# First pair's projections written out ahead of the pipeline, later weights loaded behind its stacks

## Chip, cores and metric

One core of one Trainium2 chip. The metric is device time in microseconds (us) of one execution, the median of several runs. Engines: PE is TensorE, DVE is VectorE, ACT is ScalarE, POOL is GpSimd, SP is SyncE, which here issues every DMA on one queue.

## What is computed

A gated block over 64 sequences of 128 tokens with 256 channels: windowed cross attention with 16 heads of 16, whose result is scaled by tanh of a gate and added to x; then a mixture of 8 experts, two per token, added in the same way.

```python
x = x + tanh(g_xattn) * attn(layernorm(x), ctx, ctx, wq, bq, wk, bk, wv, bv, wo, bo)
h = layernorm(x)
probs = softmax(h @ gate_w.T)                       # 8 experts, the best 2 of each token
mixed = sum over top 2 of prob * silu(h @ expert_w[e].T + expert_b[e])
x = x + tanh(g_ffn) * (mixed @ combine_w.T)
```

## The kernel before

**Pairs and steps.** Two sequences form a pair; there are 32 pairs. The pipeline has six stages and 37 steps: in step i the pairs i, i-1, ..., i-5 are each in one stage. Every engine runs its own list `step(i, r)`, written out by hand, and waits on semaphores. TensorE's list also has `turn(...)`, which waits until the last user of a PSUM bank has read it.

**Stage 0** of a pair: context and x are loaded; TensorE transposes the context (`transpose_context`), ScalarE takes its high part (`context_hi`), VectorE the low part (`context_lo`); TensorE projects the keys (`keys`); ScalarE adds the bias (`keys_out`, L869); POOL splits k into three bf16 parts (`first_keys`, `rest_keys`); SP copies the parts into the stack KS with six DMAs (`stack_keys`, L382). For the queries x is normalised first (`statistics_1` on VectorE, `deviation_1` on POOL, `norm_1` on ScalarE, L792), then the same way follows (`transpose_xn`, `xn_hi`, `xn_lo`, `queries`, `queries_out`, `first_queries`, `rest_queries`, `stack_queries`). `values` projects the values. C_T, X_T, KEYS and QUERIES are all bank 3, so they follow each other.

**Stages 1 and 2** of a pair: scores (L466), row maxima on VectorE (L1087), the maxima turned into rows and copied into two rows of QS by SP (`stack_maxima`, L400), transposed scores (L482), exponentials, masks on POOL (`mask`, L1323), product with the values (L498), output projection. Stages 3 to 5: router, experts, combination.

**Weights.** `prepare` transposes a weight on TensorE (L518); ScalarE rounds the high part, VectorE subtracts for the low part (`low_part`, L1007). WK, WQ and WV (EARLY) are prepared before step 0. The rest is prepared between steps 1 and 2, in `prepare_late` of TensorE, ScalarE and VectorE: WO, WC, the router's gate, the eight experts, and at the end the product of the value bias with WO (L593). Four banks take turns.

**The shift.** The normalised input of the experts has a constant 1 in its last channel. Therefore from every row of an expert's weights its last column is subtracted (`minus_last`, L1026), and the bias takes that column's place. The same is done to the gate, without a bias. Before, VectorE does it between step 0 and step 1 (`shift_gate`, `shift_experts`).

**SP's order at the start:** constants, WK, context, x, WQ, WV, four bias columns, gates, two biases, eight experts, WO, WC, gate, eight expert biases in columns; then the steps: the stacks of keys of pair 0, context and x of pair 1, the stacks of queries of pair 0, its maxima, and so on.

Of the kernel before, what the change touches and what calls it, by code (L numbers as in the profile page):

```python
# [5 lines left out]
P = 128  # L6
# [16 lines left out]
def flamingo_block(  # L23
# [51 lines left out]
    with ExitStack() as ctx:  # L75
# [11 lines left out]
        eb_col = sb("eb_col", [P, NE, KC])  # L87
# [90 lines left out]
        ROW_BANK = [3, 3]  # L178
        EARLY_BANK = [0, 1, 2]
# [28 lines left out]
        ew_biased = sem("ew_biased")  # L208
        bias_multiplied = sem("bias_multiplied")
# [105 lines left out]
        N_SECOND = 16 * 6  # L315
# [5 lines left out]
        def _(sp):  # L321
# [8 lines left out]

            sp.dma_start(cst[:], consts).then_inc(ld_consts, 16)
            load_weights(WK)
            sp.dma_start(c_in[:], c_pairs[0]).then_inc(c_loaded, 16)
            sp.dma_start(x_in[:], x_pairs[0]).then_inc(x_loaded, 16)
            load_weights(WQ)
            load_weights(WV)
            for col, b in ((bk_col, L0_xattn_bk), (bq_col, L0_xattn_bq)):
                for a in range(KC):
                    sp.dma_start(col[:, a:a + 1], b[a * P:(a + 1) * P].rearrange("(h d) -> d h", d=HD),
                                 allow_slow_non_contiguous=True).then_inc(ld_second, 16)  # L340
# [7 lines left out]
            for e in range(NE):  # L348
                sp.dma_start(w_nat[:, 6 + e], L0_ffn_expert_w[e].rearrange("(a p) c -> p a c", p=P)
                             ).then_inc(ld_experts, 16)  # L350
            load_weights(WO)
            load_weights(WC)
            sp.wait_ge(w_cleared, 1)
            sp.dma_start(w_nat[0:NE, 5, 0, :], L0_ffn_gate_w).then_inc(ld_gate, 16)
            for e in range(NE):
                sp.dma_start(eb_col[:, e, :], L0_ffn_expert_b[e].rearrange("(a p) -> p a", p=P),
                             allow_slow_non_contiguous=True).then_inc(ld_rest, 16)
# [69 lines left out]
        def _(pe):  # L427
# [94 lines left out]
            for n, m in enumerate(EARLY):  # L522
# [15 lines left out]
            def transpose_context(p):  # L538
                pe.wait_ge(c_loaded, 16 * p + 16)
                transpose4(banks[C_T], c_in, ct_done)  # L540

            def keys(p):
# [3 lines left out]
                project_T(banks[KEYS], WK, cT_hi, cT_lo, k_done)  # L546
# [7 lines left out]
            def transpose_xn(p):  # L554
                pe.wait_ge(xn_ready, p + 1)
                transpose4(banks[X_T], xn, xt_done)

            def queries(p):
# [3 lines left out]
                project_T(banks[QUERIES], WQ, xT_hi, xT_lo, q_done)  # L562
# [34 lines left out]
            def prepare_late():  # L597
# [3 lines left out]
                pe.wait_ge(ew_biased, 1)  # L601
                pe.wait_ge(consts_ready, 2)
                pe.wait_ge(max_ready, 3)
                for n in range(N_LATE):
                    if n >= N_PREP:
# [7 lines left out]
            def step(i, r):  # L613
# [12 lines left out]
                if on[0]:  # L626
# [30 lines left out]
                if on[0]:  # L657
# [37 lines left out]
                if on[0]:  # L695
# [17 lines left out]
                if on[0]:  # L713
# [50 lines left out]

            step(0, 0)
# [8 lines left out]
        def _(act):  # L774
# [4 lines left out]
            def prepare_early():  # L779
                act.wait_ge(gates_ready, 1)  # L780
                for n, m in enumerate(EARLY):
                    act.wait_ge(w_transposed, n + 1)
                    g = scale_of[m]
                    nc.scalar.activation(w_hi[:, m], banks[EARLY_BANK[n]][:, :].rearrange("p (k c) -> p k c", k=KC),
                                         ACT.Copy, scale=gates[:, g:g + 1]).then_inc(w_hi_ready, 1)
# [50 lines left out]
            def context_hi(p):  # L836
# [3 lines left out]
                hi_of(banks[C_T], cT_hi, cTh_ready)  # L840

            def xn_hi(p):
                act.wait_ge(xt_done, p + 1)
                wait(act, q_done, p)
                hi_of(banks[X_T], xT_hi, xTh_ready)
# [17 lines left out]
            def keys_out(p):  # L863
                act.wait_ge(k_done, p + 1)
                if isinstance(p, int) and p == 0:
                    act.wait_ge(consts_ready, 2)
                wait(act, k_split, 4 * p)
                for k in range(KC):
                    last = nc.scalar.activation(k32[:, k, :], banks[KEYS][:, k * 256:(k + 1) * 256], ACT.Identity,  # L869
# [3 lines left out]
            def queries_out(p):  # L873
                act.wait_ge(q_done, p + 1)
                wait(act, q_split, 4 * p)
                for k in range(KC):
                    last = nc.scalar.activation(q32[:, k, :], banks[QUERIES][:, k * 256:(k + 1) * 256], ACT.Identity,
# [31 lines left out]
            def step(i, r):  # L909
# [7 lines left out]
                if on[0]:  # L917
# [7 lines left out]
                if on[0]:  # L925
# [6 lines left out]
                if on[0]:  # L932
# [8 lines left out]
                if on[0]:  # L941
# [8 lines left out]
                if on[0]:  # L950
# [24 lines left out]
            prepare_early()  # L975
# [7 lines left out]
        def _(dve):  # L983
# [12 lines left out]
            v.memset(vz[:], 0.0)  # L996
            v.memset(one_z[:], 0.0)
            v.memset(KS[0][PARTS:P], 1.0)
            v.memset(KS[1][PARTS:P], 1.0).then_inc(pads_set, 1)
# [11 lines left out]
            def prepare_early():  # L1011
                for n, m in enumerate(EARLY):
                    dve.wait_ge(w_hi_ready, n + 1)
                    low_part(banks[EARLY_BANK[n]], m, w_lo_ready)
# [5 lines left out]
                v.tensor_scalar(bq_col[:], bq_col[:], SCALE, None, ALU.mult)  # L1020
                dve.wait_ge(gates_ready, 2)
                v.tensor_scalar(bo_row[:], bo_row[:], gates[:, 1:2], None, ALU.mult).then_inc(consts_ready, 2)

            def minus_last(rows):

# [389 lines left out]
```

## Time and profile before

| | |
|---|---|
| median of 3 runs | 1068.67 us (1068.15 to 1069.1) |
| the profiled execution | 1066.81 us, span 1065.1 us |
| busy | PE 994.8 us (93%), ACT 887.9 (83%), DVE 854.8 (80%), POOL 577.7 (54%) |
| chain that ended last | PE 48%, ACT 34%, issue 9%, DVE 5% |

The span is from the first to the last instruction of one execution; durations of single instructions come from it. The busy shares are means over the whole span. The start is different: in the first 40 us TensorE is busy for about a third, and it is there that the change lies.

### The profile page before, as it was taken

What the parts mean: (1) busy time and instruction counts of PE and PEld (TensorE: products, weight loads), DVE (VectorE), ACT (ScalarE), POOL (GpSimd) and SP (SyncE); (2) the same over time, 40 slices, a digit from 0 to 9 for tenths busy, and PEclk for the clock granted to TensorE, in tenths of its full rate; (3) what the DMA queues carried; (4) which work ended last, traced back from release to release, by engine and by line L of the source; (5) the groups of instructions that cost most, each with busy time, mean ns of one, the idle gap of its engine ahead of it and who ended that gap; (6) DMA issues with size and microseconds to landing.
All of it is one profiled execution on the core that took longest, in us unless ns stands there. A gap on an engine that the chain in (4) does not pass through costs nothing.

```text
span 1065.1 us, 31485 instructions
## 1 busy us (share of the span) xinstructions
PE 994.8 (93%) x10558; PEld 822.7 (77%) x10558; DVE 854.8 (80%) x3539; ACT 887.9 (83%) x1647; POOL 577.7 (54%) x1029
## 2 busy tenths in 40 slices
PE   4486999999999999999999999999999999999976
PEld 3365888888888888888888888888888888888755
DVE  6565888888888888888888888888888888888864
ACT  2153988888899888888998888889988888898876
POOL 2355655665565556655655566556655665655310
PEclk9598999999999999999999999999999999999998
DMA  6556555453455654544565545345555444454000
GB/s 166 79 87 90 91 101 98 78 85 70 81 96 102 101 94 83 77 75 81 98 101 101 95 81 77 73 81 100 101 101 95 80 76 76 80 101 81 22 11 20
DMA packets 101552, 90.18 MB, mean 85 GB/s; under 512 B 15880, under 2 KB 101392, under 8 KB 101392
## 3 DMA queue, kind: packets, MB, share of 16 engines
q1 hardware_dynamic: 101392, 88.18, 47.5%
q8 instruction: 85, 1.39, 0.7%
q14 instruction: 75, 0.61, 0.2%
HBM read 28.89 MB, written 8.39 MB: 35 GB/s over the span
## 4 chain that ended last, share of the span: by engine, by line
PE 48%; ACT 34%; issue 9%; DVE 5%; DMA 2%; SPq 2%; POOL 1%; ACTq 0%; DVEq 0%; POOLq 0%
PE bank L510 20%; PE bank L452 9%; ACT L907 7%; ACT L904 6%; ACT eT_own L799 6%; PE bank L443 5%; ACT xn L792 4%; ACT bank L824 4%; PE bank L434 4%; PE bank L482 2%; PE bank L466 2%; PE bank L498 2%; PE bank L572 2%; DVE x2T_lo L989 2%; ACT k L869 2%
## 5 line engine op out<-in xcount | busy, mean ns | idle before, releaser
L1087 DVE CUSTOM_DVE_ANT_0 unused<-bank,cst 128x128 f32<-128x128 f32 x1024 | 228.2, 286 | 25.9 <-PE bank L466 25.0
L510 PE MATMUL bank<-ew_hi,x2T_hi 128*128 128x512 f32 x512 | 211.1, 412 | 3.5 <-DVE mix L1115 3.5
L510 PE MATMUL bank<-ew_lo,x2T_hi 128*128 128x512 f32 x512 | 202.6, 396 | 0.0
L510 PE MATMUL bank<-ew_hi,x2T_lo 128*128 128x512 f32 x512 | 202.6, 396 | 0.0
L1115 DVE SCALAR_TENSOR_TENSOR mix<-bank,w_tok,mix 128x256 f32<-128x256 f32 x448 | 186.5, 475 | 19.3 <-ACT bank L824 19.3
L907 ACT ACT_TABLE_LOAD x128 | 164.2, 1283 | 2.2
L904 ACT ACT_TABLE_LOAD x128 | 164.2, 1283 | 2.2
L824 ACT ACTIVATE bank<-bank 128x512 f32<-128x512 f32 x256 | 148.7, 582 | 1.7 <-PE bank L510 0.9
L1096 DVE RECIPROCAL inv_sum<-bank 128x256 f32<-128x256 f32 x64 | 111.1, 1736 | 8.2 <-PE bank L498 8.1
L510 PEld LDWEIGHTS bank<-ew_hi,x2T_lo 128*128 128x128 f32 x512 | 96.4, 188 | 23.2
L510 PEld LDWEIGHTS bank<-ew_hi,x2T_hi 128*128 128x128 f32 x512 | 96.7, 189 | 20.2 <-DVE mix L1115 5.1
L510 PEld LDWEIGHTS bank<-ew_lo,x2T_hi 128*128 128x128 f32 x512 | 96.9, 189 | 14.9
L1323 POOL TENSOR_SCALAR_AFFINE_SELECT w_nat<-w_nat 128x512 f32<-128x512 f32 x96 | 59.3, 635 | 78.0 <-ACT w_nat L799 78.0
L1323 POOL TENSOR_SCALAR_AFFINE_SELECT eT_own<-eT_own 128x512 f32<-128x512 f32 x160 | 97.1, 635 | 6.4 <-ACT eT_own L799 6.0
L799 ACT ACTIVATE eT_own<-bank 128x512 f32<-128x512 f32 x160 | 88.2, 597 | 12.9 <-PE bank L482 12.9
L466 PE MATMUL bank<-KS,QS 96*128 96x128 bf16 x1024 | 86.7, 223 | 9.1 <-DMA QS<-q_part 6.1
L482 PE MATMUL bank<-QS,KS 98*128 98x128 bf16 x1024 | 80.5, 222 | 8.0 <-DMA QS<-max_row 6.3
L1087 DVE DVE_READ_ACCUMULATOR2_ANT neg_max<- 128x1 f32 x1024 | 85.0, 83 | 0.1
L466 PEld LDWEIGHTS bank<-KS,QS 96*128 96x128 bf16 x1024 | 61.6, 99 | 29.8 <-issue 15.5
L482 PEld LDWEIGHTS bank<-QS,KS 98*128 98x128 bf16 x1024 | 58.6, 99 | 33.6 <-issue 29.3
L1263 POOL TENSOR_SCALAR ve<-mv 128x2 f32<-128x2 f32 x64 | 12.2, 191 | 123.8 <-DVE mv L1071 123.7
L1339 POOL TENSOR_TENSOR cmp_eq<-cmp_eq,cst 128x128 f32<-128x128 f32 x32 | 13.2, 412 | 109.2 <-DVE cmp_eq L1182 109.2
(143 smaller groups left out, 2439.9 us busy)
## 6 DMA issues: line engine op xcount, KB each, us to landing
KS<-k_part SPq DMA_DIRECT2D x192, 128.0 KB, 4.5
QS<-q_part SPq DMA_DIRECT2D x192, 128.0 KB, 4.6
c_in<-in_ctx_dram SPq DMA_DIRECT2D x32, 256.0 KB, 5.4
x_in<-in_x_dram SPq DMA_DIRECT2D x32, 256.0 KB, 5.6
x_res<-in_x_dram SPq DMA_DIRECT2D x32, 256.0 KB, 5.3
out_dram<-y SPq DMA_DIRECT2D x32, 256.0 KB, 2.3
w_nat<-in_L_ffn_expert_w_dram SPq DMA_DIRECT2D x8, 256.0 KB, 5.3
QS<-max_row SPq DMA_DIRECT2D x128, 4.0 KB, 1.8
```

Source lines behind the costliest of these rows:

```text
L452: last = mm(bank[:, s * 256:(s + 1) * 256], l, r, start=n == 0, stop=n == len(terms) - 1)
L466: last = mm(bank[:, g * P:(g + 1) * P], QS[b][0:PARTS, h, s, :], KS[b][0:PARTS, h, s, :], start=u not in MASK_PE, stop=u not in MASK_PE or ...
L482: last = mm(bank[:, g * P:(g + 1) * P], KS[b][0:PARTS + 2, h, s, :], QS[b][0:PARTS + 2, h, s, :], start=True, stop=True)
L510: last = mm(bank[:, :], l, r, start=n == 0, stop=n == len(terms) - 1)
L799: nc.scalar.activation(eT[u], banks[T_BANK[u]][:, :].rearrange("p (g t) -> p g t", g=4), ACT.Exp).then_inc(exp_ready, 1)
L824: nc.scalar.activation(unit, unit, ACT.Silu).then_inc(silu_ready, 1)
L904: nc.scalar.activation(table[:, k:k + 1], table[:, 0:1], ACT.Silu)
L907: nc.scalar.activation(table[:, k:k + 1], table[:, 0:1], ACT.Exp)
L1087: last = v.tensor_tensor_reduce(unused[:, u % 2, g, :], bank[:, g * P:(g + 1) * P], causal, -1.0, 3.4e38, ALU.add, ALU.min, accum_out=neg_ ...
L1096: v.reciprocal(inv_sum[:], bank[:, 1]).then_inc(inv_ready, 1)
L1115: ins = v.scalar_tensor_tensor(out=mix[:, s, :], in0=term, scalar=w, in1=mix[:, s, :], op0=ALU.mult, op1=ALU.add)
L1323: g.affine_select(eT[u], eT[u], pattern=[[0, 4], [1, P]], compare_op=ALU.is_ge, fill=0.0, base=0, channel_multiplier=-1).then_inc(masked, 1)
```

## The change

The stage 0 of pair 0 is taken out of the step lists of all engines and written out ahead of them, with banks of its own (3, 4, 5, 6 in place of 3 four times). Only `values(0)` stays in step 0. The x load goes first on SP, and the key and query bias columns are loaded ahead of WV. Expert, output, combine and gate weights are loaded behind the query stacks of pair 0. The expert biases come in one load as 16 rows and are transposed by TensorE. The shift goes from VectorE, between steps 0 and 1, to POOL, between steps 1 and 2 (SHIFT_STEP = 2). VectorE's memsets of KS and the other constants go behind pair 0's first stage.

```diff
+        C_T0, X_T0, KEYS0, QUERIES0 = 3, 4, 5, 6
+        SHIFT_STEP = 2
...
         @block.sync
+            sp.dma_start(x_in[:], x_pairs[0]).then_inc(x_loaded, 16)
             sp.dma_start(cst[:], consts).then_inc(ld_consts, 16)
             load_weights(WK)
             sp.dma_start(c_in[:], c_pairs[0]).then_inc(c_loaded, 16)
-            sp.dma_start(x_in[:], x_pairs[0]).then_inc(x_loaded, 16)
             load_weights(WQ)
-            load_weights(WV)
...
+            load_weights(WV)
...
-            for e in range(NE):
-                sp.dma_start(w_nat[:, 6 + e], ...).then_inc(ld_experts, 16)
-            load_weights(WO)
-            load_weights(WC)
-            sp.wait_ge(w_cleared, 1)
-            sp.dma_start(w_nat[0:NE, 5, 0, :], L0_ffn_gate_w).then_inc(ld_gate, 16)
-            for e in range(NE):
-                sp.dma_start(eb_col[:, e, :], ..., allow_slow_non_contiguous=True).then_inc(ld_rest, 16)
+            def load_late():
+                sp.wait_ge(w_cleared, 1)
+                sp.dma_start(w_nat[0:NE, 5, 0, :], L0_ffn_gate_w).then_inc(ld_gate, 16)
+                load_weights(WO)
+                load_weights(WC)
+                sp.dma_start(eb_rows[:], L0_ffn_expert_b.rearrange("e (a p) -> (e a) p", p=P)).then_inc(ld_rest, 16)
+                for e in range(NE):
+                    sp.dma_start(w_nat[:, 6 + e], ...).then_inc(ld_experts, 16)
...
                 stack(QS[b], q_part, (0, 0, 0, 1, 1, 2), q_stacked)
+                if p == 0:
+                    load_late()
...
         @block.tensor
             def prepare_late():
...
                 pe.wait_ge(gate_shifted, 2)
-                pe.wait_ge(ew_biased, 1)
                 pe.wait_ge(consts_ready, 2)
+                pe.wait_ge(ld_rest, 16)
                 pe.wait_ge(max_ready, 3)
+                nc.tensor.transpose(banks[PREP_BANK[len(LATE)]][:, 0:2 * NE], eb_rows[:], ...).then_inc(eb_transposed, 1)
                 for n in range(N_LATE):
+                    if n == len(LATE):
+                        pe.wait_ge(ew_biased, 1)
...
+            prepare_first(0)
+            transpose_context(0)
+            prepare_first(1)
+            transpose_xn(0)
+            keys(0)
+            prepare_first(2)
+            queries(0)
+            pe.wait_ge(k32_ready, 1)
+            pe.wait_ge(q32_ready, 1)
             step(0, 0)
...
         @block.scalar
-            prepare_early()
+            act.wait_ge(gates_ready, 1)
+            high_part(0)
+            context_hi(0)
+            norm_1(0)
+            high_part(1)
+            xn_hi(0)
+            keys_out(0)
+            high_part(2)
+            queries_out(0)
+            residual_gates()
...
         @block.vector
-            v.memset(vz[:], 0.0)
-            v.memset(KS[0][PARTS:P], 1.0)
-            v.memset(KS[1][PARTS:P], 1.0).then_inc(pads_set, 1)
...
+            def prepare_late():
                 dve.wait_ge(ew_shifted, 1)
-                v.tensor_copy(w_nat[:, 6:6 + NE, :, C - 1], eb_col[:]).then_inc(ew_biased, 1)
+                dve.wait_ge(eb_transposed, 1)
+                v.tensor_copy(w_nat[:, 6:6 + NE, :, C - 1], <bank of eb>).then_inc(ew_biased, 1)
...
-            prepare_early()
-            step(0, 0)
-            shift_gate()
-            shift_experts()
-            for i in range(1, LATE_STEP):
+            statistics_1(0)
+            v.memset(vz[:], 0.0)
+            low_first(0)
+            context_lo(0)
+            low_first(1)
+            scale_query_bias()
+            xn_lo(0)
+            low_first(2)
+            v.memset(KS[0][PARTS:P], 1.0)
+            constants()
+            for i in range(0, LATE_STEP):
                 step(i, i)
             prepare_late()
...
         @block.gpsimd
+            def minus_last(rows):
+                return g.tensor_scalar(rows[:, 0:C - 1], rows[:, 0:C - 1], rows[:, C - 1:C], None, ALU.subtract)
...
+            deviation_1(0)
+            first_keys(0)
+            rest_keys(0)
+            first_queries(0)
+            rest_queries(0)
+            for i in range(SHIFT_STEP):
+                step(i, i)
+            shift_gate()
+            shift_experts()
+            run_steps(pool, step, SHIFT_STEP)
```

`constants` on VectorE memsets KS[1], waits for the biases, and makes the constant tiles; every stage-0 call in the step lists now has the condition `p[0] > 0`, `values` excepted. `first(p, bank, bank_of_first)` picks pair 0's own bank.

## Rows read from the trace of the kernel before

**Rows 1.** Stretch, length, busy PE, PEld, DVE, ACT, POOL (x), clock, DMA share, GB/s.

```profile
140.00:160.00 20.00, 20.00 (x197) 16.82 (x197) 17.05 (x51) 19.76 (x35) 11.68 (x24) 1.00 0.78 132
```

**Rows 2.** Chain of waits: start and length in us, what.

```profile
16.55 2.91 PE bank L443 x12
...
33.18 7.83 DMA QS<-q_part
...
63.29 1.93 PE bank L593 x8
```

**Rows 3.** Timeline, first stage: start, length in us, engine, line [idle, releaser].

```profile
5.11 1.09 PE L518 MATMUL bank<-cst,w_nat 128*128 128x128 f32 x4 [5.11 <-DMA w_nat<-in_L_xattn_wk_dram]
...
6.28 1.28 ACT L784 ACT_TABLE_LOAD   x1 [6.28 <-PE bank L518]
...
7.85 3.47 DVE L999 MEMSET KS<- 32x4096 bf16 x1 [0.80 <-issue]
...
9.39 0.69 ACT L784 ACTIVATE w_hi<-bank,gates 128x512 fp32r<-128x512 f32 x1 [1.12 <-PE bank L518]
...
12.36 0.58 ACT L777 ACTIVATE cT_hi<-bank 128x512 fp32r<-128x512 f32 x1
13.85 0.36 DVE L1017 COPY mix<-bv_col 128x128 f32<-128x128 f32 x2 [0.37 <-DMA bo_row<-in_L_xattn_bo_dram]
...
17.55 1.09 ACT L792 ACTIVATE xn<-x_in,rs 128x256 f32<-128x256 f32 x2 [4.61 <-POOL rs L1268]
```

**Rows 4.** Timeline: SyncE's stack issues, and the first transposed scores.

```profile
24.46 3.91 SPq L382 DMA_DIRECT2D KS<-k_part  x6
...
48.23 1.21 SPq L400 DMA_DIRECT2D QS<-max_row  x2
...
53.53 0.91 PE L482 MATMUL bank<-QS,KS 98*128 98x128 bf16 x8
```

**Rows 5.** Stretches of 2 us, columns as in rows 1: late loads, then stacks.

```profile
16.00:18.00 2.00, 1.45 (x7) 1.49 (x8) 0.40 (x1) 0.46 (x1) 1.29 (x4) 1.00 1.10 349
...
30.00:32.00 2.00, 0.00 (x0) 0.00 (x0) 1.29 (x6) 0.00 (x0) 0.00 (x0) 0.56 1.14 122
```

**Rows 6.** Timeline, end of step 1 and the late preparation.

```profile
56.36 0.62 PE L482 MATMUL bank<-QS,KS 98*128 98x128 bf16 x8
...
58.49 1.41 DVE L1007 SCALAR_TENSOR_TENSOR w_lo<-bank,gates,w_hi 128x512 fp32r<-128x512 f32 x2 [6.12 <-ACT w_hi L814]
58.60 1.82 POOL L1323 TENSOR_SCALAR_AFFINE_SELECT w_nat<-w_nat 128x512 f32<-128x512 f32 x3
...
59.95 5.01 DVE L1058 TENSOR_TENSOR ew_lo<-bank,ew_hi 128x512 fp32r<-128x512 f32 x8
...
60.37 0.64 POOL L1323 TENSOR_SCALAR_AFFINE_SELECT eT_own<-eT_own 128x512 f32<-128x512 f32 x1
...
65.78 0.61 PE L482 MATMUL bank<-QS,KS 98*128 98x128 bf16 x8 [0.56 <-issue]
```

**Rows 7.** POOL's groups by form: busy us, mean ns of one, idle before.

```profile
L1291 POOL TENSOR_SCALAR x_kept<-x 128x512 f32<-128x512 f32 x32 | 20.3, 634 | 12.2 <-issue 12.1
L1342 POOL TENSOR_TENSOR cmp_gt<-cmp_gt,cmp_eq 128x128 f32<-128x128 f32 x32 | 14.7, 459 | 2.5
...
L1259 POOL TENSOR_SCALAR max_part<-neg_max 128x16 bf16<-128x16 f32 x64 | 13.0, 204 | 67.5 <-DVE neg_max L1087 66.1 <-issue 0.3
```

**Rows 8.** Groups by form until 66 us: VectorE's shift.

```profile
L1026 DVE TENSOR_SCALAR w_nat<-w_nat 128x255 f32<-128x255 f32 x16 | 7.7, 552 | 0.7 <-DMA eb_col<-in_L_ffn_expert_b_dram 0.7
```

**Rows 9.** Stretches of 2 us around TensorE's wait before 92 us.

```profile
90.00:92.00 2.00, 0.00 (x0) 0.00 (x0) 0.75 (x2) 0.00 (x0) 0.00 (x0) 0.50 1.18 165
...
96.00:98.00 2.00, 2.00 (x34) 1.46 (x34) 0.00 (x0) 0.60 (x1) 0.00 (x0) 0.50 0.01 1
```

**Rows 10.** Timeline: POOL's small memsets at the start.

```profile
0.33 0.10 POOL L1394 MEMSET const-float32-1.0<- 128x1 f32 x1
0.36 0.10 POOL L1394 MEMSET const-bfloat16-1.0<- 128x1 bf16 x1
```

More of the change, by code:

```diff
@@ L864, in keys_out @@
                 act.wait_ge(k_done, p + 1)
-                if isinstance(p, int) and p == 0:
-                    act.wait_ge(consts_ready, 2)
+                if p == 0:
+                    act.wait_ge(ld_cols, 64)
                 wait(act, k_split, 4 * p)
                 for k in range(KC):
-                    last = nc.scalar.activation(k32[:, k, :], banks[KEYS][:, k * 256:(k + 1) * 256], ACT.Identity,
+                    last = nc.scalar.activation(k32[:, k, :], first(p, KEYS, KEYS0)[:, k * 256:(k + 1) * 256], ACT.Identity,
                                                 bias=bk_col[:, k:k + 1])
@@ L874, in queries_out @@
                 act.wait_ge(q_done, p + 1)
+                if p == 0:
+                    act.wait_ge(consts_ready, 1)
                 wait(act, q_split, 4 * p)
                 for k in range(KC):
-                    last = nc.scalar.activation(q32[:, k, :], banks[QUERIES][:, k * 256:(k + 1) * 256], ACT.Identity,
+                    last = nc.scalar.activation(q32[:, k, :], first(p, QUERIES, QUERIES0)[:, k * 256:(k + 1) * 256], ACT.Identity,
                                                 bias=bq_col[:, k:k + 1])
@@ L916, in step @@
                     exps(p[2], 5)
-                if on[0]:
+                if on[0] and p[0] > 0:
                     context_hi(p[0])
@@ L924, in step @@
                     silu(p[4], 6)
-                if on[0]:
+                if on[0] and p[0] > 0:
                     norm_1(p[0])
@@ L931, in step @@
                     fetch_exp(3)
-                if on[0]:
+                if on[0] and p[0] > 0:
                     keys_out(p[0])
@@ L940, in step @@
                     logits_out(p[3])
-                if on[0]:
+                if on[0] and p[0] > 0:
                     xn_hi(p[0])
@@ L949, in step @@
                     silu(p[3], 0)
-                if on[0]:
+                if on[0] and p[0] > 0:
                     queries_out(p[0])
@@ L1009, in low_part, with low_first, scale_query_bias, constants @@
                                        op0=ALU.mult, op1=ALU.subtract).then_inc(ready, 1)
[L1011 to L1014, printed above, removed]
+            def low_first(n):
+                dve.wait_ge(w_hi_ready, n + 1)
+                low_part(banks[EARLY_BANK[n]], EARLY[n], w_lo_ready)
+            def scale_query_bias():
+                dve.wait_ge(ld_cols, 64)
+                v.tensor_scalar(bq_col[:], bq_col[:], SCALE, None, ALU.mult).then_inc(consts_ready, 1)
+            def constants():
+                v.memset(KS[1][PARTS:P], 1.0)
                 dve.wait_ge(ld_second, N_SECOND)
@@ L1202, in step @@
                     normalise(p[2], 0)
-                if on[0]:
+                if on[0] and p[0] > 0:
                     context_lo(p[0])
@@ L1216, in step @@
                     row_max(p[1], 5)
-                if on[0]:
+                if on[0] and p[0] > 0:
                     xn_lo(p[0])
@@ L1256, in _, with shift_gate, shift_experts @@
             g.memset(half_neg[:], -0.5)
+            def minus_last(rows):
+                return g.tensor_scalar(rows[:, 0:C - 1], rows[:, 0:C - 1], rows[:, C - 1:C], None, ALU.subtract)
+            def shift_gate():
+                wait_alone(pool, ld_gate, 16)
+                minus_last(w_nat[0:NE, 5, 0, :]).then_inc(gate_shifted, 1)
+                pool.wait_ge(gate_shifted, 1)
+                g.memset(w_nat[0:NE, 5, 0, C - 1:C], 0.0).then_inc(gate_shifted, 1)
+            def shift_experts():
+                wait_alone(pool, ld_experts, 16 * NE)
+                for e in range(NE):
+                    for a in range(KC):
+                        last = minus_last(w_nat[:, 6 + e, a, :])
+                last.then_inc(ew_shifted, 1)
             def round_to(dst, src):
@@ L1345, in step @@
                 p, on = stages(i)
-                if on[0]:
+                if on[0] and p[0] > 0:
                     deviation_1(p[0])
```

90 lines of the change are left out of this document (40 added, 50 removed).

## Prediction

> **What bounds the kernel now.** I read the stretches of 20 us first. From 140 us on TensorE works through whole stretches [rows 1], and nothing of the change touches that steady part, so its worth is read from one number: how much earlier or later step 2 begins, the first step after all weights are ready. Everything behind it hangs on it: the chain of waits runs from the late preparation into step 2 and on without a release from anything older. Then I followed the chain and the timeline of the first 66 us. It has three parts.
>
> The first stage. Keys are projected from 16.55 to 19.46 us [rows 2]. They come so late because VectorE first spends 3.47 us on each of two KS memsets [rows 3] and then waits until 13.85 us for the bias row `bo_row` [rows 3], before it gets to the statistics and the low part of the context. The key stacks are issued from 24.46 us [rows 4], and the last query stack lands at 41.0 us [rows 2], after which the first scores start. Between them the DMA engines do not pause (share 1.14 at 122 GB/s, [rows 5]), so from the first key issue to the first scores it is 16.55 us of queue.
>
> Step 1's first scores follow that landing, and its last transposed scores end at 57.0 us [rows 6].
>
> The late preparation: VectorE's low parts begin at 58.49 us with WO and WC, go on with the experts from 59.95 us, and step 2 begins at 65.78 us [rows 6]. That is 7.29 us from the first low part to step 2. The subtraction of the last column ("shift") is long done then: by the kernel's order VectorE makes it behind step 0, 16 instructions in 7.7 us [rows 8], while TensorE waits for the stacks.
>
> **First stage, removed and moved.** The x load now goes first on SP: one issue (3.91 us for six, 0.65 us) and 256 KB (0.75 us at 349 GB/s, [rows 5]) ahead of the constants and WK. TensorE's first transposes ended at 6.2 us [rows 3]; I put them at 6.9 us. From there the chain is ScalarE's: table load 1.28, high part of WK 0.69, high part of the context 0.58, norm 1.09 [rows 3], with 0.2 us of hand-overs 10.7 us. Then four transposes of xn (1.09 at the low clock, the price of [rows 3]) and the keys (2.91), end 14.7 us instead of 19.46. VectorE's shares (statistics, two low parts) lie beside this: the two KS memsets and the constants are moved behind them. **Gain 4.7 us.** From the end of the keys to the first key issue it was 5.0 us, all POOL and ScalarE, and stays so: 19.7 us. The transposes of WV (1.09) and the queries (2.91) now follow the keys, so q is out about when POOL has split k, where POOL waited for it before. SP still issues keys, c, x, queries. The 16.55 us of queue behind the first issue stay; first scores at 36.3 us. Bounds: 3.5 us (loads 1.2 us later) to 6 us (keys at the full clock). An unknown: the KS memsets now run while POOL splits k and q. No row has such a pair; at worst POOL loses both, 6.9 us, at best nothing. Nearest are POOL's masks beside VectorE's expert low parts, which took their usual 0.6 us [rows 6], so I take nothing and leave the rest to the upper end.
>
> **Loads.** The eight expert loads, WO, WC, gate and one bias load are now issued behind the first query stacks, 12 issues of 0.65 us, about 29 to 36 us, and the eight bias loads in 4-byte pieces go. They are 2.6 MB, 7.5 us at the rate of [rows 5], behind the query stacks in the queue: landed at about 44 us. Behind them on SP and in the queue stand the maxima of pair 0: issued at 48.23 us before [rows 4], so at 43.5 us now. TensorE reaches the transposed scores at 53.53 us [rows 4], now 48.8 us. The load is hidden with about 3 us to spare; without that cover each us of it counts once.
>
> **The shift moves to POOL.** This decides the case. POOL gets to it only behind step 1, that is behind its four masks of pair 0, which ended at 61.0 us [rows 6] and end at 56.3 us now. No row has a POOL subtraction with a column as its scalar. Nearest is the one-input copy x1_kept, 634 ns for 512 elements, and 204 ns for 16 [rows 7]: on that line 255 elements take 0.41 us. Bounds: 0.36 us, since masks, three of which have 1.82 us of busy time, start 0.59 us apart [rows 6], and 0.69 us, for a two-input add costs 459 ns with 128 elements [rows 7] and the one-input line, taken twice as steep, adds 0.22 us for 127 more. I take 0.41, as it reads one tile. Gate shift 0.41, memset 0.1, two waits 0.2: 57.0 us. Sixteen instructions: 6.6 us, 63.6 us. VectorE waits for this with WO's, WC's and the gate's low parts queued behind it, copies the bias column (0.2 us) and begins its low parts at **63.8 us, where it began at 58.49**: 5.3 us late. So the early stage's 4.7 us is more than eaten: the shift, free before, stands on the path for 7 us and behind POOL's masks besides.
>
> **The clock.** TensorE is done with step 1 at 52.3 us and then waits for the gate shift (57.0), transposes three weights and waits again until 63.8 us. From 90 to 92 us TensorE also waits, and the granted clock is 0.50, 1.2 GHz in place of 2.4; from 96 to 98 us, up to six us into the work that follows, it is 0.50 still [rows 9]. At the high level VectorE sets the pace, 0.63 us an expert (5.01 for eight, [rows 6]). At the low level four transposes cost 1.0 us or more [rows 3], TensorE sets the pace, and the bias product of 1.93 us [rows 2] doubles. All at the low level: 8 x 1.0, 3.9, addition 0.5: step 2 at 76.2 us, 10.4 late. All at the high level: 63.8 + 7.3 = 71.1, 5.3 late. With six us at the low level, as from 92 to 98 us: six experts to 69.8, the other two on TensorE to 70.7, bias product to 72.6, addition to 73.1: **7.3 us late.** I take that.
>
> The Trainium skill speaks against this change too: "TensorE: Matmul & The Clock Gate", section "HAM oscillation — how this bites in real kernels", says that waits between bursts of matmuls send the array back to the low clock, and that each burst then starts cold. The row of 90 to 92 us agrees; by the rule alone all of the late preparation would be at the low level.
>
> **Rivals.** (1) POOL's subtraction is dear, 0.69 us: 16 x 0.28 = 4.5 us more, 11.8 us late, 1080.5. For it: the scalar is read from the tile. Against: the one-input rows. Dearer yet: POOL needs twice VectorE's 0.48 us (7.7 us for 16, [rows 8]): 15.4 us, 8.8 more, 1084.8; the one-input row is against that too. The Trainium skill, "GPSIMD Engine Reference", section "4.1 Engine selection", has a rule that points this way: elementwise work belongs on VectorE, as GpSimd is about half as fast with two inputs, though near it with one. (2) The other side: POOL's sixteen independent subtractions overlap, as its small memsets do that start 0.03 us apart though each takes 0.10 [rows 10]. It decides at POOL, from 0.08 us apiece: 1.3 us instead of 6.6, VectorE begins at 58.5, no loss, and at 0.03 apiece 0.8 us earlier; with the upper bound of the stage's gain 2.1 us earlier, 1066.6. For it: no waits between them. Against: masks overlap by 0.05 us only. (3) The late loads land later than the maxima need: 3 us to spare are gone if they run at 200 GB/s, half of [rows 5], then step 1 stretches by 3 us: 1079. (4) The delay is taken up later: TensorE stands still before 92 us [rows 9]; if that shrinks by what is lost, 1068.7. Against: the maxima it waits for are themselves released by step 2. (5) The low clock holds through all of the late preparation: 10.4 us late, 1079.1. For it: transposes with waits between them. Against: from 63.8 us on TensorE has work without a pause.
>
> **How the numbers follow.** The profiled execution took 1066.81 us (span 1065.1); it lies 1.86 us under the median of 1068.67. The delay is added to the median: 1068.67 + 7.3 = 1076.0. The forecast has 53 in 100, with its own range from +3.2 (stage gains 6, POOL 0.36, high clock) to +8.5 (stage gains 3.5): 1071.9 to 1077.2. Low clock throughout 12. Dear subtraction 8, dearer yet 2, overlap 10 (faster 6, same 4), late loads 6, taken up later 9 (same 7, faster 2). Range 1069 to 1081: it holds the forecast, the low clock, the dear subtraction and the late loads, 79 in 100, and a little of the delay taken up. Measurements tell 0.2%, 2.1 us. Faster 0.08, within 0.11, slower 0.81.
>
> **What would show it.** Right: first scores near 36 us; POOL's sixteen subtractions behind its fourth mask, at 0.4 us each; VectorE's copy of the bias column behind them, at 63 to 64 us; granted clock 0.50 in the expert transposes; step 2's first transposed scores between 70 and 76 us; the steady part unchanged. Wrong: those scores before 65.8 us, above all if POOL's subtractions take 0.1 us; key stacks issued after 22 us (memsets hold POOL); or step 2 late and the end not.

## The result, and the profile after

| | median of 5 runs | range |
|---|---|---|
| before | 1068.67 us | 1066.85 to 1070.29 |
| after | 1076.74 us | 1076.26 to 1079.56 |

The ratio is 1.0085, with a 95% interval of 1.0065 to 1.0105: slower by 8.1 us. The forecast was 1076.0. The totals lie 0.7 us apart, but that is luck: it is a sum of misses of several us in opposite directions, and one of them, the price of POOL's subtraction, is as large as the whole delay. The rows show them one after the other. The profiled execution took 1079.49 us (span 1077.8), near the slow end of the range; a second profiled execution of the same kernel, shown among the experiments, took 1076.29 us.

Timeline of the changed kernel, first stage (start, length in us, engine, line, operation, count, idle before and its releaser):

```profile
13.97 0.84 ACT L897 ACTIVATE k<-bank,bk_col 128x256 f32<-128x256 f32 x2 [1.97 <-PE bank L455]
...
17.08 3.47 DVE L1276 MEMSET KS<- 32x4096 bf16 x1 [0.91 <-issue]
...
17.69 1.16 POOL L1355 TENSOR_TENSOR k_part<-k,k_part 128x512 bf16<-128x512 f32 x1
...
18.94 3.87 SPq L392 DMA_DIRECT2D KS<-k_part  x6
...
34.72 1.46 PE L478 MATMUL bank<-KS,QS 96*128 96x128 bf16 x12 [5.73 <-DMA QS<-q_part]
```

The first stage does what it was to do, and more. The key bias is added from 13.97 us, right behind the keys, which ended at 19.46 us before [rows 2]; the key stacks are issued from 18.94 us where it was 24.46 [rows 4]; the first scores start at 34.72 us where it was 41.06, right behind the landing of the last query stack both times [rows 2]. That is 6.3 us of gain. VectorE's KS memset from 17.08 us lies across POOL's second part of k: POOL's 1.16 us there are the same as in undisturbed places. So the unknown of the prediction (0 to 6.9 us) came out at nothing.

Timeline of the changed kernel, end of step 1 and the late preparation:

```profile
49.52 0.62 PE L494 MATMUL bank<-QS,KS 98*128 98x128 bf16 x8
...
51.63 1.81 POOL L1372 TENSOR_SCALAR_AFFINE_SELECT w_nat<-w_nat 128x512 f32<-128x512 f32 x3
...
53.39 0.64 POOL L1372 TENSOR_SCALAR_AFFINE_SELECT eT_own<-eT_own 128x512 f32<-128x512 f32 x1
54.02 0.93 POOL L1291 TENSOR_SCALAR w_nat<-w_nat 8x255 f32<-8x255 f32 x1
...
55.13 14.60 POOL L1291 TENSOR_SCALAR w_nat<-w_nat 128x255 f32<-128x255 f32 x16
...
69.77 0.18 DVE L1068 COPY w_nat<-bank 128x16 f32<-128x16 f32 x1 [24.37 <-POOL w_nat L1291]
69.86 1.40 DVE L1043 SCALAR_TENSOR_TENSOR w_lo<-bank,gates,w_hi 128x512 fp32r<-128x512 f32 x2
...
70.01 6.32 PE L530 MATMUL bank<-cst,w_nat 128*128 128x128 f32 x32 [12.12 <-DVE w_nat L1068]
...
78.62 0.61 PE L494 MATMUL bank<-QS,KS 98*128 98x128 bf16 x8 [0.56 <-issue]
```

Step 1 now ends at 50.14 us, 6.8 us ahead of before [rows 6], so the maxima of pair 0 were not held by the late loads (the stretch of 40 to 42 us below, with 245 GB/s, is the last that the loads fill; from 42 to 44 us it is 5 GB/s). POOL's fourth mask ends at 54.03 us. Then the gate's subtraction takes 0.93 us for 8 partitions, and the sixteen subtractions of the experts 14.60 us, 0.91 us apiece. VectorE's copy of the bias column is released by them at 69.77 us after 24.37 us of idling, its low parts begin at 69.86 us where they began at 58.49 us before, and step 2 begins at 78.62 us where it was 65.78 [rows 6]: 12.8 us late.

Stretches of 2 us of the changed kernel (stretch, length, then busy time with the count of PE, PEld, DVE, ACT and POOL, then the granted clock, DMA share, GB/s):

```profile
40.00:42.00 2.00, 1.61 (x13) 1.22 (x13) 1.48 (x13) 0.27 (x1) 1.82 (x4) 0.81 0.79 245
...
62.00:64.00 2.00, 0.00 (x0) 0.00 (x0) 0.00 (x0) 0.00 (x0) 2.00 (x3) 0.50 0.00 0
...
72.00:74.00 2.00, 2.00 (x11) 2.00 (x11) 1.74 (x3) 1.48 (x3) 0.00 (x0) 0.50 0.00 0
...
76.00:78.00 2.00, 2.00 (x12) 1.50 (x9) 1.89 (x3) 1.01 (x3) 0.00 (x0) 1.00 0.00 0
```

From 62 to 64 us nobody works but POOL, and TensorE's granted clock is 0.50, 1.2 GHz. It stays at 0.50 in the first experts' transposes (72 to 74 us) and is 1.00 from 76 to 78 us. From the low parts to step 2 it takes 8.76 us, where it was 7.29 us before. The 32 transposes take 6.32 us over all, and in the stretch of 72 to 74 us TensorE is busy throughout and VectorE is not, so in the part at the low clock TensorE sets the pace, as forecast.

### The profile page after: what moved, and what is told of

Its sections match the earlier page's. It is cut to its first block, busy times and chain, and to the rows that moved or that the text cites. A ratio compares the mean times of both kernels' runs of the same rounds, so it can differ in the third digit from the quotient of the medians.

```text
span 1077.8 us, 31482 instructions
## 1 busy us (share of the span) xinstructions
PE 995.8 (92%) x10559; PEld 825.2 (77%) x10559; DVE 848.5 (79%) x3521; ACT 887.2 (82%) x1647; POOL 593.5 (55%) x1047
## 4 chain that ended last, share of the span: by engine, by line
PE 44%; ACT 37%; issue 10%; DVE 4%; POOL 2%; SPq 1%; DMA 1%; ACTq 0%; DVEq 0%; POOLq 0%
PE bank L522 19%; PE bank L464 8%; ACT L937 8%; ACT eT_own L827 6%; ACT L934 6%; PE bank L455 5%; ACT xn L820 5%; ACT bank L852 4%; PE bank L446 3%; PE bank L494 2%; DVE x2T_lo L1028 2%; PE bank L586 2%; ACT k L897 2%; PE bank L478 2%; POOL w_nat L1291 1%
## 5 line engine op out<-in xcount | busy, mean ns | idle before, releaser
L1312 POOL TENSOR_SCALAR ve<-mv 128x2 f32<-128x2 f32 x64 | 12.3, 192 | 116.7 <-DVE mv L1096 116.7
```

## Experiments

**The price of one POOL subtraction.** The first question was why 255 elements cost 0.91 us and not 0.41. In the changed kernel the first expert kept its pair of subtractions, and each of the other seven got a pair of another form (shortened here).

```diff
-                for e in range(NE):
-                    for a in range(KC):
-                        last = minus_last(w_nat[:, 6 + e, a, :])
+                # expert by expert, r = w_nat[:, 6 + e, a, :], n = C - 1:
+                    minus_last(r)
+                    g.tensor_scalar(r[:, 0:n], r[:, 0:n], 0.5, None, ALU.subtract)
+                    g.tensor_scalar(r[:, 0:n], r[:, 0:n], 1.0, 1.0, ALU.mult, ALU.mult)
+                    g.tensor_scalar(r[:, :], r[:, :], half_neg[:, 0:1], None, ALU.subtract)
+                    g.tensor_scalar(r[:, 0:C // 2], r[:, 0:C // 2], r[:, C - 1:C], None, ALU.subtract)
+                    g.tensor_tensor(r[:, 0:n], r[:, 0:n], r[:, C - 1:C].broadcast_to([P, n]), ALU.subtract)
+                    g.tensor_scalar(r[:, 0:n], r[:, 0:n], r[:, C - 1:C], None, ALU.mult)
+                    g.tensor_scalar(r[:, :], r[:, :], 1.0, 1.0, ALU.mult, ALU.mult)
```

> Only the price of POOL's instructions is looked at: the first expert is shifted as in the changed kernel, the other seven experts' pairs of instructions are replaced by other forms, so the weights of seven experts are not the reference's. The prediction's theory: 255 elements cost about 0.41 us in every one-input form, column scalar or constant, and the 0.91 us of the changed kernel comes from something around it. Rival A: the scalar that is a column makes it dear: 0.9 us for 255 elements and about 0.5 for 128 with a column, 0.41 with a constant, whatever the operation (subtract, multiply). Rival B: the odd width makes it dear: 0.9 for 255 with a constant too, 0.41 for 256. The two-input form with the column broadcast: 0.69 by the rows of before.

POOL's groups by form from 50 to 75 us (busy us, mean ns of one):

```profile
L1291 POOL TENSOR_SCALAR w_nat<-w_nat 128x255 f32<-128x255 f32 x2 | 1.9, 954 | 0.0
L1312 POOL TENSOR_SCALAR w_nat<-w_nat,half_neg 128x256 f32<-128x256 f32 x2 | 1.9, 947 | 0.0
...
L1306 POOL TENSOR_SCALAR w_nat<-w_nat 128x255 f32<-128x255 f32 x2 | 1.7, 881 | 0.0
L1315 POOL TENSOR_SCALAR w_nat<-w_nat 128x128 f32<-128x128 f32 x2 | 1.2, 620 | 0.0
L1318 POOL TENSOR_TENSOR w_nat<-w_nat 128x255 f32<-128x255 f32 x2 | 1.2, 628 | 0.0
...
L1309 POOL TENSOR_SCALAR w_nat<-w_nat 128x255 f32<-128x255 f32 x2 | 0.8, 444 | 0.0
```

L1291 is the kernel's own form, 954 ns. A column from another tile with 256 elements (L1312) is the same, so neither the odd length nor reading the scalar from the tile that is written is the cause. A constant in its place (L1306) still costs 881 ns. Half the elements (L1315) cost 620, so the slope is (954 - 620) / 127 = 2.6 ns an element, with 0.28 us on top. Two constant multiplications (L1309) cost 444 ns, near the forecast's line of 0.41, and the subtraction with two whole inputs (L1318) 628 ns. The expected theory fell, and the rival on the column accounts for 73 ns of the price (954 against 881).

The forms still differed in two ways, one operation or two, and subtraction or multiplication. A second set of forms, for the second to the eighth expert, took these apart (in words here, with the lines of the kernel).

```diff
+                    subtract column, mult 1.0    (L1306)
+                    subtract 0.5, mult 1.0       (L1309)
+                    mult 1.0 alone               (L1312)
+                    mult 1.0, mult 1.0           (L1315)
+                    mult 1.0, subtract 0.5       (L1318)
+                    mult 1.0, subtract column    (L1321)
+                    two inputs, subtract         (L1324)
```

> Again only POOL's prices; seven experts' shifts are replaced by other forms, so their weights are not the reference's. The first look showed 0.88 us with a constant and one operation, 0.96 with a column and one operation (multiply as well as subtract), 0.44 with two constant operations. Theory: what makes it dear is that the instruction has one operation only: multiply by 1.0 alone 0.9 us, subtract then multiply 0.42 to 0.5 with a constant and with a column. Rival: the column or the subtraction makes it dear and one operation alone does not: multiply by 1.0 alone 0.44, every form with a subtraction or a column 0.88 or more.

The same view of this kernel (the forms of L1318 and L1321, left out, took 1115 and 1188 ns):

```profile
L1306 POOL TENSOR_SCALAR w_nat<-w_nat 128x255 f32<-128x255 f32 x2 | 2.4, 1200 | 0.0
...
L1309 POOL TENSOR_SCALAR w_nat<-w_nat 128x255 f32<-128x255 f32 x2 | 2.2, 1112 | 0.0
...
L1312 POOL TENSOR_SCALAR w_nat<-w_nat 128x255 f32<-128x255 f32 x2 | 1.7, 884 | 0.0
...
L1315 POOL TENSOR_SCALAR w_nat<-w_nat 128x255 f32<-128x255 f32 x2 | 0.8, 442 | 0.0
...
L1324 POOL TENSOR_TENSOR w_nat<-w_nat 128x255 f32<-128x255 f32 x2 | 1.2, 632 | 0.0
```

Both theories fell. A single operation is not what is dear, as two operations with a subtraction are dearer still (1112 to 1200 ns), and subtraction is not it either, as one multiplication alone costs 884 ns. Only two constant multiplications in one instruction are cheap, and that is the form of both one-input rows that the prediction had [rows 7]: in the kernel before, L1291 (`x_kept`) and L1259 (`max_part`) both multiply by 1.0 and again by 1.0. Why that form is quick stays open.

**Does this price decide the total?** If so, half as many subtractions give back 8 x 0.91 = 7.3 us. In the same set of runs the changed kernel ran once more.

```diff
-                for e in range(NE):
+                for e in range(NE // 2):
                     for a in range(KC):
                         last = minus_last(w_nat[:, 6 + e, a, :])
```

> POOL shifts only the first four of the eight experts; the last column of the other four is not subtracted, so their weights are not the reference's. Theory: POOL's shift stands alone on the path between step 1 and step 2, so eight instructions less of 0.91 us take 7.3 us off: 1069.4 us. Rival: step 2 is late for the low clock or for the loads, and POOL's length is covered: less than 1.5 us off, 1075 us or more.

> The changed kernel unchanged, timed beside the others on the same chip and profiled again. Theory: step 2 begins 11 to 13 us later than before by the profiles, and a second execution differs from the first by up to 3 us in how long TensorE stays at the low clock in step 1 and in the late preparation; median 1076 to 1079 us. Rival: what is lost is not at step 2 but spread over the later steps: step 2 begins at another time by more than 3 us and the end is the same.

Half the shift: 1071.14 us (1069.28 to 1072.91), ratio 1.0031 (1.0019 to 1.0043). The changed kernel again: 1078.40 us (1076.29 to 1079.22), ratio 1.0090 (1.0071 to 1.0109). The difference is 7.3 us, as the theory had it. (In the kernel with half the shift four experts keep their last column unsubtracted.) The second profile of the changed kernel, timeline, first transposed scores of step 2, and the end of TensorE's next long wait:

```profile
77.78 0.61 PE L494 MATMUL bank<-QS,KS 98*128 98x128 bf16 x8 [0.56 <-issue]
...
103.69 1.01 PE L494 MATMUL bank<-QS,KS 98*128 98x128 bf16 x8 [5.73 <-DMA QS<-max_row]
```

They start 12.0 us later than before. The span of this execution is 1074.5 us, 9.4 more than before, so 2.6 us of the delay do not arrive at the end here, while in the first profile 12.7 of 12.8 us do. TensorE's next long wait, for the maxima of a pair, ends 11.5 us late (before it ended at 92.20 us), the first output is stored 10.7 us late (before it was at 147.9 us), and the rest of the difference goes by about 0.04 us a pair after that. Executions of one kernel differ by 3 us. The two profiles of the changed kernel show one difference behind step 2's start: from 86 to 88 us the granted clock is 0.50 in the first and 1.00 in the second. Why it falls in one and not in the other was not found.

A cheaper subtraction on POOL itself tests the price from the other side. The form with two inputs does the same arithmetic.

```diff
-                return g.tensor_scalar(rows[:, 0:C - 1], rows[:, 0:C - 1], rows[:, C - 1:C], None, ALU.subtract)
+                n = rows.shape[0]
+                return g.tensor_tensor(rows[:, 0:C - 1], rows[:, 0:C - 1],
+                                       rows[:, C - 1:C].broadcast_to([n, C - 1]), ALU.subtract)
```

> The changed kernel with POOL's subtraction written as a two-input subtraction with the column broadcast, 0.63 us against 0.95 in the looks at prices, at the same place. Theory: POOL's price counts one for one: 17 x 0.31 = 5.3 us less, 1071 to 1073 us. Rival: the clock and the hand-overs eat it: 1075 us or more.

Timeline of this kernel, POOL:

```profile
53.18 0.60 POOL L1292 TENSOR_TENSOR w_nat<-w_nat 8x255 f32<-8x255 f32 x1
...
53.93 9.15 POOL L1292 TENSOR_TENSOR w_nat<-w_nat 128x255 f32<-128x255 f32 x16
```

Sixteen now take 9.15 us, 5.45 less; low parts begin at 63.20 us, and step 2 at 71.59, 6.2 to 7.0 us ahead of the changed kernel's two profiles. Of that the price gives 5.8 us (5.45, and 0.33 for the gate); 0.6 to 0.8 us are not its doing, as step 1 was through that much earlier in this execution. The time is 1071.61 us (1070.26 to 1074.57), ratio 1.0038 (1.0025 to 1.0050), 5.1 and 6.8 us under the changed kernel's two medians. Within what executions differ by, the price of POOL's shift counts one for one.

**The shift by itself.** The kernel before, with nothing but the shift moved to POOL behind step 1:

```diff
 vector:
-            step(0, 0)
-            shift_gate()
-            shift_experts()
 gpsimd:
-            step(0, 0)
-            run_steps(pool, step, 1)
+            for i in range(2):
+                step(i, i)
+            shift_gate()
+            shift_experts()
+            run_steps(pool, step, 2)
```

> The kernel before with one part of the change alone: the shift leaves VectorE's place between steps 0 and 1 and goes to POOL behind step 1; first stage and loads stay. Theory: POOL's masks end at 61.0 us, gate shift 1.1, sixteen at 0.91 make 76.7 us; in this kernel the whole late preparation waits for that, nine us from TensorE's first transpose to step 2 and 1 to 2 us more at the low clock: step 2 at 86.5 to 88 us instead of 65.8, 1088 to 1091 us. Rival: the shift on POOL is partly covered in the kernel before as TensorE and ScalarE have other work there: 1080 us or less.

1089.80 us (1086.77 to 1090.05), ratio 1.0206 (1.0189 to 1.0223). First transposed scores of step 2, timeline:

```profile
86.16 0.61 PE L482 MATMUL bank<-QS,KS 98*128 98x128 bf16 x8 [0.56 <-issue]
```

They are 20.4 us late. The shift moved by itself costs 21.6 us of the median; whatever else the change does gives back more than half of it. About 2.4 us of that are not POOL's: this kernel keeps TensorE's old wait, so that WO, WC and the gate are transposed behind the shift too, and the low parts begin 2.45 us after VectorE's copy (78.59 against 76.14 us), where the changed kernel needs 0.09.

**The rest of the change by itself.** The changed kernel with the shift back on VectorE, behind its step 1:

```diff
 vector:
             for i in range(0, LATE_STEP):
                 step(i, i)
+            shift_gate()
+            shift_experts()
             prepare_late()
 gpsimd:
-            shift_gate()
-            shift_experts()
             run_steps(pool, step, SHIFT_STEP)
```

> The changed kernel with the shift back on VectorE, but behind step 1, everything else as changed. Theory: POOL's place and price cost what the change loses; VectorE ends step 1 at 45.5 us, needs 0.4 us for the gate and 5.6 to 7.7 us for the sixteen, so its low parts begin at 51.5 to 54 us instead of 69.9, and step 2 at 59 to 63 us: 1062 to 1066 us, faster than before by 3 to 7 us. Rival: the first stage's gain does not reach step 2 whatever engine shifts: 1068 us or more.

1059.53 us (1059.21 to 1060.22), ratio 0.9917 (0.9901 to 0.9933): faster than before by 9.0 us. (The two profiles differ by 7.1 us, spans 1058.0 and 1065.1, as the profiled execution of before lies under its median.) Timeline of this kernel:

```profile
45.95 4.28 DVE L1067 TENSOR_SCALAR w_nat<-w_nat 128x255 f32<-128x255 f32 x16
...
47.97 2.72 POOL L1310 TENSOR_SCALAR q_part<-q 128x512 bf16<-128x512 f32 x1 [1.60 <-ACT q L907]
...
50.07 0.62 PE L494 MATMUL bank<-QS,KS 98*128 98x128 bf16 x8
...
52.26 1.41 DVE L1043 SCALAR_TENSOR_TENSOR w_lo<-bank,gates,w_hi 128x512 fp32r<-128x512 f32 x2 [1.11 <-ACT w_hi L842]
```

VectorE needs 4.28 us for the sixteen, 0.27 us each, where it needed 0.48 before [rows 8], and it is through before the last transposed scores are. The late preparation takes 7.28 us, as it did before. The low parts begin 6.2 us ahead of before. The one loss is POOL's: its split of q takes 2.72 us beside VectorE's run, where such a split takes 0.62 elsewhere, and it ends 0.5 us behind VectorE's last subtraction. The Trainium skill, "SBUF — State Buffer", section "Who interferes with whom", says that VectorE in a two-port mode contends with GpSimd for a port pair that they share, that whoever issues first has it for the whole instruction, and that the other engine then stands still. That POOL stood still until VectorE's run was over agrees with it; no row shows in which mode VectorE was. In the kernel before the two shared otherwise: beside the same sixteen instructions POOL's splits of q took 0.81 and 0.72 us (at 25.75 and 27.96 us), and it was VectorE that was slower, 0.48 us apiece. Why was not tried.

**Covers for the shift.** TensorE, VectorE and POOL wait for the stacks from about 23 to 34 us. If the late loads go ahead of the stacks, the shift can lie there, on either engine.

```diff
 sync, both:
-                if p == 0:
-                    load_late()
...
+            load_late()            # ahead of the steps, behind bo_row
 on POOL:
-        SHIFT_STEP = 2
+        SHIFT_STEP = 1
 on VectorE:
             constants()
+            shift_gate()
+            shift_experts()
             for i in range(0, LATE_STEP):
```

> The changed kernel with the late loads issued ahead of the first stage's stacks (behind the bias row) and the shift still on POOL, but ahead of step 1. Theory: place decides, not the engine: POOL needs 15.6 us from 22.7 to 38.3 us, in the wait for the stacks; the next that needs POOL is the deviation of pair 1, whose result is wanted at 41 us. Step 2 at 59.5 to 62 us, 1060 to 1063 us. Rival: POOL's price is paid wherever the shift stands, or the loads hold back the key stacks: 1068 us or more.

> Late loads issued ahead of the stacks, the shift on VectorE in the wait for the stacks, the rest as changed. Theory: the gain comes from the first stage by hand alone, and loads behind the stacks bring nothing of it, as they were hidden before too: 1059 to 1061.5 us, within 1.5 us of the kernel with VectorE's shift behind step 1. Rival: the loads must be behind the stacks for the gain, since 2.6 MB ahead of the key stacks delay them: 1063 us or more.

On POOL: 1061.43 us (1060.17 to 1062.13), ratio 0.9929 (0.9911 to 0.9947). On VectorE: 1058.62 us (1058.06 to 1059.05), ratio **0.9902** (0.9882 to 0.9922), the lowest median of all, 10.2 us under the kernel before in the same set of runs. So the loads need not stand behind the stacks for the gain: with them ahead the kernel is no slower than with VectorE's shift behind step 1 (the ratios' intervals overlap; the place of the shift differs too). Timeline with the shift on POOL:

```profile
23.53 14.66 POOL L1291 TENSOR_SCALAR w_nat<-w_nat 128x255 f32<-128x255 f32 x16
...
32.32 1.46 PE L478 MATMUL bank<-KS,QS 96*128 96x128 bf16 x12 [4.17 <-DMA QS<-q_part]
...
38.28 0.19 POOL L1312 TENSOR_SCALAR ve<-mv 128x2 f32<-128x2 f32 x1
...
51.39 0.62 PE L494 MATMUL bank<-QS,KS 98*128 98x128 bf16 x8
```

And on VectorE:

```profile
25.82 4.27 DVE L1067 TENSOR_SCALAR w_nat<-w_nat 128x255 f32<-128x255 f32 x16
...
32.51 1.46 PE L478 MATMUL bank<-KS,QS 96*128 96x128 bf16 x12 [3.69 <-DMA QS<-q_part]
...
48.63 0.62 PE L494 MATMUL bank<-QS,KS 98*128 98x128 bf16 x8
```

POOL's 14.66 us do not fit under the wait: pair 1's deviation starts only at 38.28 us, behind them, and step 1's last scores come 2.8 us later than with VectorE's 4.27 us. In both, the first scores come 2.2 to 2.4 us before those of the changed kernel. The queue shows where from. Stretches of 1 us in the query stacks (stretch, length, granted clock, DMA share, GB/s), first the early loads, then the changed kernel:

```profile
29.00:30.00 1.00, 0.50 1.12 187
```

```profile
31.00:32.00 1.00, 0.50 1.13 132
```

With the weights just ahead, the stacks move faster at about the same busy share; from first issue to first scores it is 13.8 us instead of 15.8.

**What the cold clock costs.** While TensorE waits for POOL it was given products whose result nobody reads, to keep its clock up.

```diff
                     if n == len(LATE):
+                        pe.wait_ge(row_ready, 2)
+                        for _ in range(12):          # 22 in the second kernel
+                            mm(banks[3][:, 0:256], ident, cst[:, 0:256], start=True, stop=True)
                         pe.wait_ge(ew_biased, 1)
```

> The changed kernel with 12 additional products of 128x256 on TensorE, into a bank that nobody reads, while it waits for the shift. Theory: the low clock in the expert transposes and the bias product costs about 2.5 us; with the granted clock at 1.00 there, step 2 begins 2 to 3 us earlier than in the changed kernel, 1074 to 1076 us. Rival: VectorE and ScalarE set the pace of the late preparation anyway and the clock costs nothing there: within 1 us of the changed kernel, 1076.5 to 1078.5 us.

With 12 products the time is 1081.33 us (1080.90 to 1081.89), ratio 1.0117 (1.0099 to 1.0134). The products ended at 65.3 us, 5.2 us before POOL did; the clock had risen to 1.00 at about 61 us and was at 0.50 again in the transposes. So this kernel did not make the condition that it was for, and says nothing on the cost. The second one has 22 products.

> As the run with 12 additional products in TensorE's wait, where the granted clock rose to 1.00 but fell again before the experts' transposes; now 22, about 11.3 us, to the end of POOL's shift. Theory: the granted clock stays at 1.00 in the expert transposes, VectorE's low parts to step 2 take 7.3 us as before and not 8.1 to 8.8: 1 to 2.5 us less than the changed kernel, 1075 to 1077 us. Rival: what is won there is lost to the products that run past POOL's end or to the clock's later falls in step 2: 1077 us or more.

The stretch of 72 to 74 us, columns as above in the changed kernel, and the timeline of the late preparation and of TensorE's next long wait:

```profile
72.00:74.00 2.00, 2.00 (x16) 1.70 (x16) 2.00 (x5) 1.94 (x5) 0.00 (x0) 1.00 0.00 0
```

```profile
70.53 1.40 DVE L1046 SCALAR_TENSOR_TENSOR w_lo<-bank,gates,w_hi 128x512 fp32r<-128x512 f32 x2
...
70.68 4.63 PE L530 MATMUL bank<-cst,w_nat 128*128 128x128 f32 x32 [1.06 <-DVE w_nat L1071]
...
77.81 0.61 PE L494 MATMUL bank<-QS,KS 98*128 98x128 bf16 x8 [0.56 <-issue]
...
106.12 1.01 PE L494 MATMUL bank<-QS,KS 98*128 98x128 bf16 x8 [8.12 <-DMA QS<-max_row]
```

Now the clock is 1.00 where it was 0.50, the transposes take 4.63 us instead of 6.32, and from the low parts to step 2 it is 7.28 us, as before. So the cold clock costs 0.85 to 1.5 us there (8.13 and 8.76 us in the two profiles of the changed kernel). The median, 1079.19 us (1077.08 to 1080.18), ratio 1.0104 (1.0089 to 1.0119), is no lower than the changed kernel's for all that. The low parts began 0.7 to 0.9 us later, and that was so before the first of the products (POOL's fourth mask ended at 54.71 us, against 54.03 and 53.83). Step 2 then begins as in the second profile of the changed kernel, but TensorE's next wait for maxima takes 8.12 us where it took 5.73 there, and ends 2.4 us later. With 12 products that wait is 5.45 us; whether the products lengthen it is not shown.

## Why the prediction came out where it did

**Right.** The step that was called decisive is so: the shift, free on VectorE, stands on the path on POOL, behind POOL's masks and ahead of every late low part. With it alone the kernel is 21.6 us slower, with the shift on VectorE the same change is 9.0 us faster than before. The loads behind the stacks are hidden. The memsets of KS do not hold POOL. TensorE waits, its clock falls and stays low for most of the experts' transposes in the first profile and for about half of them in the second; from low parts to step 2 it was 8.1 to 8.8 us, forecast 9.3. The steady part is unchanged: outputs from the second to the last lie 11.8 to 12.8 us behind those of before in the first profile, without a trend; in the second they close up by about 0.04 us a pair. Of the signs that the prediction named, three missed: the price of a subtraction, VectorE's copy at 69.77 us (63 to 64), and step 2, at 77.78 and 78.62 us (70 to 76).

**The step that failed** is "on that line 255 elements take 0.41 us". It is 0.91. The line was drawn through two sizes of one and the same form, two constant multiplications, the only quick form that the two sets of forms found; the subtraction has another. The upper bound, 0.69 (its two terms give 0.68), was below the value too; the nearest was the rival "dearer yet" with 0.96, which had 2 in 100, and its reason (twice VectorE's 0.48) is not what the runs show, as VectorE itself takes 0.27 undisturbed. The rule cited with it, "GPSIMD Engine Reference", section "4.1 Engine selection" of the Trainium skill, points the right way in where the work belongs, but its near parity for one input does not hold for this form: 0.91 us stands against 0.27 to 0.48 on VectorE. Two constant multiplications, 0.44, come nearer to it; no run has that form on VectorE.

**Mis-sized:** the first stage's gain, 4.7 us, upper bound 6; it was 6.3 at the first scores and 6.8 at the end of step 1. The keys were out 0.8 us sooner than reckoned, and the queue from first issue to first scores took 15.8 us instead of 16.55. Two readings behind this term were loose. VectorE's wait for the bias row ended at 13.85 us, but it was 0.37 us long [rows 3]; the time since the second memset had gone into low parts of weights. And the granted clock is 1.00 at the transposes of [rows 3]; that 1.09 us is the price at the low clock is shown by four transposes of the kernel before at 33.88 us, 1.08 us at 0.50.

**How the sum still closed.** In us, forecast to second profile: step 1 and the masks 2.3 earlier; gate subtraction and waits 0.4 dearer; sixteen subtractions 8.0 dearer; the late preparation 1.2 shorter; the low parts in that execution 0.2 earlier. Step 2 comes at 77.78 us, 4.7 later than the forecast's 73.1. Of the 12.0 us against before, 2.6 do not reach the end. And the delay was added to the median of before, while the profiled execution from which it was read lies 1.86 us under that median, and the second profile 0.45 us under the changed kernel's: 1.4 us less. 1076.0 + 4.7 - 2.6 - 1.4 = 1076.7. The 4.7 us have shown causes; what becomes of the 2.6 us is open. That the rest cancels them is luck: the changed kernel's second median, 1078.40, lies 2.4 us above the forecast.

**The rivals.** Overlap on POOL fell: 0.91 apiece. Late loads did not bind. Low clock throughout fell, as the granted clock is 0.50 from 72 to 74 us and 1.00 from 76 us to the end of the late preparation. With it fell the prediction's reading of the Trainium skill, "TensorE: Matmul & The Clock Gate", section "HAM oscillation — how this bites in real kernels", that all of the late preparation would be at the low level; that a burst starts cold after a wait agrees with the stretch of 72 to 74 us. "The delay is taken up later" holds for a fifth of it in one profile and for nothing in the other; the wait that was named for it, 6.34 us before, is 5.73 us in that profile, so it takes up 0.6 us at most.

## What to carry to other kernels

Before work is moved to another engine, look for a row of that engine with the same form, and not only the same number of inputs: forms with one input and 255 elements differed here by a factor of two to three. Ask then what the moved work lies behind and beside: on POOL it stood behind the masks with all others waiting, on VectorE, behind step 1 or in the wait for the stacks, it was covered, and the change went from 0.9% slower to 0.8 and 1.0% faster. A total that agrees with the forecast proves none of its terms; check each against its row.

## What the runs showed of the hardware

POOL's tensor-scalar instruction with 255 fp32 elements took 0.88 to 1.20 us in every form tried but one: with two constant multiplications it took 0.44. The two-input form took 0.57 to 0.63.

VectorE's subtraction took 0.27 us in the wait for the stacks, with POOL idle, and 0.48 in the kernel before, beside POOL's splits. With the shift behind step 1 VectorE kept its 0.27, and POOL's split beside it took 2.72 us in place of 0.62.

The same SBUF-to-SBUF stacks moved at 132 GB/s without the weights ahead of them in the queue and at 187 GB/s in the like stretch when the weights went just ahead. The cause was not tried.
